# Graph attention on eight cores: four blocks of 256 rows, mask codes as fp8e5, masks as the stationary operand

**Trace summary.** One profiled execution on the slowest core, in us unless ns is written; L12 is line 12 of the kernel. 1 busy time (PEld: TensorE's weight loads), 2 busy tenths in 40 slices (PEclk: granted clock), 3 DMA queues, 4 the chain that ended last, 5 costly groups with the idle time before them and its releaser, 6 DMA issues.

```text
span 240.9 us, 4101 instructions; the slowest of 8 cores (235.4 to 240.9 us)
## 1 busy us (share of the span) xinstructions
PE 192.7 (80%) x1448; PEld 126.0 (52%) x1448; DVE 176.4 (73%) x408; ACT 173.0 (72%) x400; POOL 61.8 (26%) x58
## 2 busy tenths in 40 slices
PE   0697672974787469875699999998999999899980
PEld 0687652633654125542245455554555667688860
DVE  0133289999999899999999887389897531866424
ACT  2079909897660799997899198899995736799610
POOL 6000010599996004555300000002120100212101
PEclk9999887596575757999799999999999999999996
DMA  2999959866578878434478644624602000001000
GB/s 73 286 316 317 332 189 297 271 253 205 198 254 241 252 232 319 137 133 140 139 269 322 208 144 156 242 95 143 199 4 60 9 0 0 3 0 35 22 0 23
DMA packets 10804, 39.25 MB, mean 163 GB/s; under 512 B 1184, under 2 KB 3616, under 8 KB 10784
## 3 DMA queue, kind: packets, MB, share of 16 engines
q1 hardware_dynamic: 10784, 39.00, 49.1%
HBM read 38.47 MB, written 0.52 MB: 162 GB/s over the span
## 4 chain that ended last, share of the span: by engine, by line
PE 42%; DVE 24%; DMA 17%; issue 9%; ACT 4%; SPq 3%; DVEq 0%; POOLq 0%; POOL 0%
PE accA L430 19%; PE accC L430 18%; DMA adj<-adj 8%; DMA xT_all<-xT 8%; DVE V L606 6%; DVE T L723 4%; ACT above L510 3%; DVE C L625 3%; PE stat L388 3%; DVE WB L714 2%; DVE WD L715 2%; DVE C L636 2%; SPq L304 2%; DVE E L786 1%; SPq L301 1%
## 5 line engine op out<-in xcount | busy, mean ns | idle before, releaser
L510 ACT ACTIVATE above<-thr,dbig 128x384 fp8e4<-128x384 f32 (+1 forms) x192 | 88.3, 649 | 8.2 <-PE thr L411 5.3
L430 PE MATMUL accA<-T,WB 128*128 128x384 fp8e4 (+1 forms) x384 | 65.8, 316 | 4.4 <-DVE T L723 4.2
L430 PE MATMUL accC<-T,WD 128*128 128x384 fp8e4 (+1 forms) x384 | 65.0, 313 | 0.0
L430 PEld LDWEIGHTS accA<-T,WB 128*128 128x128 bf16 x384 | 35.9, 99 | 27.7 <-issue 10.7
L430 PEld LDWEIGHTS accC<-T,WD 128*128 128x128 bf16 x384 | 38.2, 100 | 19.3 <-issue 2.2
L606 DVE TENSOR_SCALAR V<-adj 128x1536 uint8<-128x1536 int32 (+1 forms) x48 | 46.2, 962 | 0.6 <-DMA adj<-adj 0.6
L723 DVE SCALAR_TENSOR_TENSOR T<-C,above 128x384 uint32<-128x384 uint32 x64 | 33.8, 570 | 10.0 <-ACT above L510 7.0
L871 POOL TENSOR_TENSOR WB<-WB 128x512 bf16<-128x512 f32 x16 | 24.8, 1549 | 35.8 <-DVE WD L715 26.1
L498 ACT ACTIVATE C<-accA,dbig 128x384 fp8e4<-128x384 f32 x64 | 30.8, 713 | 0.0
L636 DVE SCALAR_TENSOR_TENSOR C<-C,V 128x384 uint32<-128x384 uint32 x32 | 29.3, 916 | 0.0
L388 PE MATMUL stat<-C,WE 128*32 128x384 fp8e4 (+1 forms) x256 | 20.3, 425 | 8.8 <-DVE C L636 8.8
(11 more groups left out here) (118 smaller groups left out, 170.2 us busy)
## 6 DMA issues: line engine op xcount, KB each, us to landing
adj<-adj SPq DMA_DIRECT2D x32, 768.0 KB, 5.4
adj<-adj SPq DMA_DIRECT2D x16, 512.0 KB, 3.8
xT_all<-xT SPq DMA_DIRECT2D x8, 512.0 KB, 12.5
E<-x SPq DMA_DIRECT2D x2, 192.0 KB, 11.8
out<-E SPq DMA_DIRECT2D x2, 192.0 KB, 2.6
E<-x SPq DMA_DIRECT2D x1, 128.0 KB, 2.1
out<-E SPq DMA_DIRECT2D x1, 128.0 KB, 1.8
E<-WT SPq DMA_DIRECT2D x1, 64.0 KB, 1.9
```

The lines of the kernel that those rows point to most:

```text
L430: last = nc.tensor.matmul(acc[:, 0:BLOCKS[n]], weights[:, g * CH + c, :, part], chunk(masks[:, m % RT, :], m, c).bitcast(fp8), start=(g == ...
L510: last = nc.scalar.activation(chunk(above[:, m % NA, :], m, c).bitcast(fp8), thr[n % 2][:, 0:BLOCKS[n]], ACT.Relu, scale=-BIG, bias=dbig[: ...
```

**Starting point.**

| What | Value |
|---|---|
| time, median of 3 (lowest to highest) | 242.15 us (241.99 to 243.96) |
| the profiled execution: its span on the slowest core | 240.9 us (cores 235.4 to 240.9) |
| busy: PE, DVE, ACT, POOL | 192.7, 176.4, 173.0, 61.8 us |
| main matmuls (L430), all 768 | 65.8 + 65.0 us busy |
| stats matmuls of 384 columns (L388), 256 of them | 13.9 + 13.8 us busy |
| h for the products (L376), 128 matmuls | 13.6 + 11.6 us busy |
| ACT: above tests of 384 and 256 columns | 64.7 us / 128, 23.7 us / 64 |
| ACT: upper tests of 384 columns | 30.8 us / 64, 25.3 us / 48 |
| POOL: low halves, 32 of 512 elements | 24.8 + 20.8 us busy |
| DMA | 39.25 MB, mean 163 GB/s |

**Task.**

```python
h = input @ W                                    # input 8192 x 128, W 128 x 128
e = leaky_relu((h @ a_src)[:, None] + (h @ a_dst)[None, :], negative_slope=0.2)
valid = (adj > 0) & (h.sum(axis=1) != 0)[None, :]   # adj 8192 x 8192, int32
att = where(valid, softmax(where(valid, e, NEG), axis=1), 0.0)
L = valid.sum(axis=1)
attention = where(att >= 1e-4, att, 0.0) * L[:, None]
attention = where((att.max(axis=1) > 1e-4)[:, None], attention, 0.0)
out = layernorm(x + elu(h + attention @ h))
```

**Change tried.**

- The blocks are four of 256 rows, and a group has 8 chunks, so there are 32 steps of 2,048 columns per partition, where there were 48 of 1,536 or 1,024.
- At the start the fp32 matmuls have 4 columns, the projections alone. The constants are loaded from ScalarE's queue.
- The upper test is one ScalarE instruction of 512 columns for two blocks at once. VectorE makes none of these tests.
- The codes are fp8e5: valid is 0x78, lower 0x08. The stats read V once (count and one set of sums) and C once.
- The cut is one AND in place and one tensor_scalar with a constant, where there were two scalar_tensor_tensor.
- In the main matmuls the mask (128 nodes x 128 rows, fp8) is stationary, and high and low halves of one table together move (256 columns, bf16). Two 128-row tiles have an accumulator bank each, for both tables. VectorE adds the halves with a tensor_reduce; the copies and transposes of the accumulators are gone.
- Products: one VectorE instruction of 1,024 elements for 4 chunks, none on ScalarE. Low halves: even groups on GpSimd, odd ones on VectorE.
- 8 steps of stats precede the main matmuls of block 0; 10 more are in block 0's main loop, 8 in block 1's, 6 in block 2's.
- The end of a block works on each tile of 128 rows by itself; the elementwise steps that GpSimd made are on VectorE and ScalarE.

```diff
-BLOCKS = (384, 384, 256)
+BLOCKS = (256, 256, 256, 256)
-CH = 4
+CH = 8
-DVE_TESTS = 1
+PRODUCTS_FIRST = 6
+PRODUCTS_PER_UNIT = 2
+LOW_ON_POOL = tuple(p for p in range(NQ) if p % 2 == 0)
+MASKS_0 = (1, 2, 3, 4, 5, 8, 9, 10)
-UPPER = 0x40
-LOWER = 0x38
+LOWER = 0x08
...
# TensorE, start
-                    last = nc.tensor.matmul(trio_banks[t % len(trio_banks)][:, at:at + WIDE],
-                                            xT_all[:, k * P:(k + 1) * P], W_wide[:], start=True, stop=True)
+                    last = nc.tensor.matmul(d_banks[q % 2][:, c * NW:(c + 1) * NW], xT_all[:, k * P:(k + 1) * P],
+                                            wa_sb[:], start=True, stop=True)
...
# TensorE, stats
-                for reading, weights in ((fp8, WE4), (fp8e5, WE5)):
-                    for c in range(CH):
-                        last = nc.tensor.matmul(stat[c * SM:(c + 1) * SM, 0:BLOCKS[n]], weights[:, g * CH + c, :],
-                                                chunk(masks_of(k), k, c).bitcast(reading),
...
+                for side in range(2):
+                    for c in range(CH):
+                        source = V[:, k % NV, c, :] if side == 0 else masks_of(k)[:, c, :]
+                        at = c % 4 * SM
+                        last = nc.tensor.matmul(stat[at:at + SM, 0:BLK],
+                                                WS[:, g * CH + c, side * SM:(side + 1) * SM],
+                                                source.bitcast(fp8e5),
...
# TensorE, main
-                    for c in range(CH):
-                        for part in (HIGH, LOW):
-                            last = nc.tensor.matmul(
-                                acc[:, 0:BLOCKS[n]], weights[:, g * CH + c, :, part],
-                                chunk(masks[:, m % RT, :], m, c).bitcast(fp8),
...
+                for c in range(CH):
+                    for side, masks in ((B_SIDE, masks_of(m)), (D_SIDE, T2[:, m % RT])):
+                        first = g == 0 and c == 0 and side == B_SIDE
+                        last = nc.tensor.matmul(acc_of(j)[:, side * 2 * F:(side + 1) * 2 * F],
+                                                masks[:, c, t * P:(t + 1) * P].bitcast(fp8e5),
+                                                moving[:, g * CH + c, side, :],
+                                                start=first, stop=(g == NG - 1 and c == CH - 1),
+                                                skip_group_check=True)
...
# ScalarE
+                for c in chunks:
+                    last = nc.scalar.activation(C_pair[pair][:, c, :].bitcast(fp8), s_bank[:], ACT.Relu, scale=BIG,
+                                                bias=dbig[:, c:c + 1], saturate=False)
+                last.then_inc(upper_ready, 1)
...
# VectorE
+            def products(p):
+                dve.wait_ge(h_ready, p + 1)
...
+                vec.tensor_tensor(WBD[:, cols], h4, factor, ALU.mult).then_inc(products_made, 1)
...
-                for T, branch in ((T1, UPPER), (T2, LOWER)):
-                    last = vec.scalar_tensor_tensor(words(used(T[:, m % RT, :], m)), words(masks_of(m)), branch * WORD,
-                                                    words(used(above[:, m % NA, :], m)), ALU.bitwise_and, ALU.bitwise_and)
+                vec.tensor_tensor(words(masks_of(m)), words(masks_of(m)), words(above[:, m % NA]), ALU.bitwise_and
+                                  ).then_inc(cut_both, 1)
...
+                vec.tensor_scalar(words(T2[:, m % RT]), words(masks_of(m)), LOWER * WORD, None, ALU.bitwise_and
+                                  ).then_inc(cut_lower, 1)
...
+            def sum_acc(j):
...
+                vec.tensor_reduce(accS[:, j % TB], acc_of(j)[:].rearrange("p (s f h) -> p s f h", s=2, h=2), AX.X,
+                                  ALU.add).then_inc(acc_summed, 1)
...
# GpSimd
+            for p in LOW_ON_POOL:
+                pool.wait_ge(products_made, p + 1)
+                cols = slice(p * QUAD, (p + 1) * QUAD)
+                gp.tensor_tensor(halves[:, cols, :, :, LOW], WBD[:, cols], halves[:, cols, :, :, HIGH], ALU.subtract
+                                 ).then_inc(low_pool, 1)
```

More of the change, by code:

```diff
@@ L32 @@
 STEPS = NB * NG
+PAIR = 2 * BLK
+QUAD = 4
+NQ = NC // QUAD
 NADJ = 3
-NV = 3
+NV = 4
 NA = 3
@@ L39 @@
 XP = N // NXP
[L40 to L60, removed]
-DVE_TESTS = 1
+PER = XP // P
+NW = 4
+ADJ_BEHIND = {2: 0, 4: 1, 7: 2}
+V_BEHIND = {3: 0, 5: 1}
+C_BEHIND = {4: 0}
+MASKS_AT_MAX = 1
+MASKS_AT_EXPS = 0
+UP_EXPS = 4
+PRODUCTS_FIRST = 6
+PRODUCTS_PER_UNIT = 2
+LOW_ON_POOL = tuple(p for p in range(NQ) if p % 2 == 0)
+MASKS_0 = (1, 2, 3, 4, 5, 8, 9, 10)
+UP_HALVES_FIRST = 3
+UP_HALVES_0 = (4, 5, 6, 7, 8, 9, 10, 11)
+UP_HALVES_1 = (12, 13, 14, 15, 16, 16, 16, 16)
+AT_SUMS, AT_ROWS, AT_LOG, AT_THRESHOLD = 5, 6, 6, 6
+AT_SUM_ACC, AT_ELU, AT_ADD, AT_NORM, AT_OUT = 0, 1, 2, 3, 4
 THR = 1e-4
@@ L69 @@
 INF = 0x78
-UPPER = 0x40
-LOWER = 0x38
-U_UNIT, L_UNIT = 0.5, 1.0
-FROM_E4 = dict(upper=-0.5, lower=2.0, both=1.5)
-FROM_E5 = dict(upper=1.0, lower=-2.0, both=-1.0)
+LOWER = 0x08
+V_UNIT, U_UNIT, L_UNIT = 2.0 ** 15, 2.0 ** 13, 2.0 ** -13
+Z_LOG2 = 13
+CNT = V_UNIT / U_UNIT
 WORD = 0x01010101
@@ L107, in graph_attention @@
         xT_all = sb("xT_all", [P, N], fp32)
[L108 to L115, removed]
@@ new lines, in graph_attention @@
+        V = sb("V", [P, NV, CH, BLK], u8)
+        adj = sb("adj", [P, NADJ, CH * BLK], i32)
+        above = sb("above", [P, NA, CH, BLK], u8)
+        T2 = sb("T2", [P, RT, CH, BLK], u8)
+        WBD = sb("WBD", [P, NC, 2, F], fp32)
+        LOW, HIGH = 0, 1
+        halves = WBD[:].rearrange("p c s f -> p (c s f)").bitcast(bf16).rearrange(
+            "p (c s f h) -> p c s f h", s=2, f=F, h=2)
+        moving = WBD[:].rearrange("p c s f -> p (c s f)").bitcast(bf16).rearrange(
+            "p (c s m) -> p c s m", s=2, m=2 * F)
@@ L128, in graph_attention @@
+        WS = sb("WS", [P, NC, 2 * SM], bf16)
         s_row = sb("s_row", [P, ROWS], fp32)
         h_own = sb("h_own", [P, OWN, F], fp32)
[L131 to L138, removed]
+        xN = sb("xN", [P, OWN, F], fp32)
@@ L165, in graph_attention @@
-        thr = (thr0, thr1)
[L166 to L173, removed]
+        DB = sb("DB", [P, 2, NC], fp32)
+        D_SIDE, B_SIDE = 0, 1
@@ new lines, in graph_attention @@
+        small = sb("small", [P, 12, TB], fp32)
+        zl = sb("zl", [P, TB, 3], fp32)
+        bn = sb("bn", [P, TB, 6], fp32)
+        mv = sb("mv", [P, TB, 2], fp32)
+        vareps = sb("vareps", [P, TB], fp32)
+        rstd = sb("rstd", [P, TB], fp32)
+        minus_half = sb("minus_half", [P, 1], fp32)
+        s_bank, thr0, thr1, stat, acc0, acc1, acc2, acc3 = [
+            ps(b) for b in ("s_bank", "thr0", "thr1", "stat", "acc0", "acc1", "acc2", "acc3")]
+        thr = (thr0, thr1)
+        acc = (acc0, acc1, acc2, acc3)
@@ L241, in wait, with masks_until, masks_in, products_until @@
                 eng.wait_ge(semaphore, value)
[L243 to L273, removed]
         def block(k):
             return k // NG, k % NG
-        def chunk(ring, k, c):
-            b = BLOCKS[k // NG]
-            return ring[:, c * b:(c + 1) * b]
         def masks_of(k):
             n, g = block(k)
[L284 to L293, removed]
+            return C_pair[n // 2][:, g * CH:(g + 1) * CH, n % 2 * BLK:(n % 2 + 1) * BLK]
+        def masks_until(n, g):
+            if n < 0:
+                return NG
+            if n == 0:
+                return NG + (MASKS_0[g] if g >= 0 else 0)
+            return min(STEPS, masks_until(n - 1, NG - 1) + g + 1)
+        def masks_in(n, g):
+            return range(masks_until(n, g - 1), masks_until(n, g))
+        def products_until(n, g):
+            return NQ if n > 0 else min(NQ, PRODUCTS_FIRST + (g + 1) * PRODUCTS_PER_UNIT)
+        def products_in(n, g):
+            return range(products_until(n, g - 1), products_until(n, g))
+        def lows_before(p, pool):
+            return sum((q in LOW_ON_POOL) == pool for q in range(p))
+        def own(tab, n):
+            return tab[:, n * TB:(n + 1) * TB]
         blk = ctx.enter_context(nc.Block())
@@ new lines, in _, with group_h @@
+            for q in range(NXP):
+                pe.wait_ge(xT_loaded[q], 16)
+                if q == 0:
+                    rows_of_s(0)
+                wait(pe, sdz_copied, q - 1)
+                for c in range(PER):
+                    k = q * PER + c
+                    last = nc.tensor.matmul(d_banks[q % 2][:, c * NW:(c + 1) * NW], xT_all[:, k * P:(k + 1) * P],
+                                            wa_sb[:], start=True, stop=True)
+                last.then_inc(sdz_made, 1)
+            def group_h(p):
+                wait(pe, products_made, p - 1)
+                if 0 <= p - 2 < OWN // QUAD:
+                    pe.wait_ge(own_copied, p - 1)
+                for c in range(QUAD):
+                    k = p * QUAD + c
```

(218 more changed lines are left out.)

461 lines of the change are left out of this document (172 added, 289 removed).

**Estimate beforehand.** VectorE was taken to set the pace up to about 120 us, then TensorE, in the kernel before. Start 75, TensorE work 138, block 0 balance 4, block changes 6 and end 7 gave 230 us, range 222 to 242.

**Outcome.** Change in run time: +17.3%.

The changed kernel takes 284.67 us (median; 283.26 to 285.45) against 242.34 us for the kernel before in the same job: a ratio of 1.173, with a 95% interval of 1.166 to 1.179. The profiled execution has a span of 282.2 us. It is 17% slower, where 5% faster was forecast. In some executions the cores of one die show a lower clock and take some per cent longer; all times and ratios here are of the other executions.

The account below looks back on a forecast made before the run.

Parts of the forecast that it names:

- a start of the main matmuls near 75 us: Block 0's main matmuls, begun by 88.5 us before, were to begin near 75 us, taking 13 of 18 us gain.
- the wait at a block change: Between blocks, after the main matmuls begin: 6 us added for waits at three block changes.
- The sum: Whole kernel: 75 + 138 + 4 + 6 + 7 = 230 us.
- the start, taken as fixed: Ahead of the main matmuls: x^T and tables counted as a fixed start, set against the 18 us gain.
- The main matmuls stayed at 109 ns each: Main matmuls: 1,024 at 109 ns, the same columns as before, about 112 us, no gain expected.
- the strongest way to a slower kernel: Main matmuls: unhidden weight loads add 16 us; start gains only 5; about 250 us. Slower by over 1%: chance 0.12.
- The cut became cheaper: VectorE's cut, before two 570 ns instructions per 1,536 columns, gets cheaper and keeps VectorE under TensorE's load after the start.
- Beginning the main matmuls after 8 large steps instead of 20 small ones: Ahead of block 0's main matmuls: VectorE step work falls from 40 to 22 us; 13 of the 18 us taken.
- 138 us of work and 10 of waiting: From 75 us: TensorE's 112 main, about 14 stats, about 12 h; plus 4 for block 0's balance, 6 for block changes.
- ScalarE at 52 us in block 0: Block 0's loop near balance: VectorE about 50 us, ScalarE about 52, TensorE about 45; 4 us added for it.

**Why the prediction was wrong.**

The forecast was 230 us, from a start of the main matmuls near 75 us and TensorE busy almost without a break behind it; 284.67 us were measured, against 242.34. Waits, busy times and starts below are those of the one profiled core of each kernel.

**Main cause: the wait at a block change, which the forecast put at 6 us for three.** The changed kernel completes the next block's row sums in group 5 of 8 (counted from 0) and has ScalarE copy them in group 5 too, ahead of its above tests (against the threshold) of group 6; its logarithm of their mantissas stands likewise before the tests of group 7. ScalarE works in order, so it stood idle 30.8 us for the sums and 17.1 us for the mantissas, and TensorE 33.1 us, most of it in turn, for the masks that VectorE cuts by these tests. The kernel before had the copy in group 13 of 16, three to four of its half-size groups behind the last step of the sums, and stood 5.18 and 2.88 us there. With the copy and the logarithm one group later, and nothing else changed, the kernel took 260.04 us, 24.6 us less, and TensorE's wait fell to 14.3 us. About a third of the gain is the clock: TensorE was busy 8.5 us less with the same instructions, at a mean granted clock of 0.96 instead of 0.91, and idle 17.1 us less. The Trainium skill, "PSUM — Partial Sum Buffer", section "Engine vs sequencer instructions", states that ScalarE's queue is strictly first in, first out; the 14.10 us in which ScalarE stood before the copy with tests of its own ready behind it agree. The sum added up each engine's load and never asked in which order ScalarE meets its waits; that is the step that failed.

**Second: the start, taken as fixed.** The forecast counted the start before the tables as it was. The first main matmul came at 91.9 us instead of 75, and two parts of the diff made most of that.
- The constants went from SyncE's queue, ahead of x^T, to ScalarE's queue, and the last of them now landed 13.7 us after issue instead of 3.1. With the constants put back there, the kernel took 277.60 us, 7.1 us less. The Trainium skill, "DMA: Bandwidth & Descriptors", section "Issuing engines are not separate DMA queues", states that loads of all issuing engines run on the same 16 DMA engines and interleave; the trace agrees, since blocks of x^T and of the adjacency words, of 512 and 1,024 KB, were in flight in those 13.7 us. Whether the other queue or the large loads ahead of them counts was not separated.
- The projections went from 131 columns to 4, which seems to remove work. They took 27.3 us, 213 ns a matmul, at the lower of TensorE's two clock levels all the way, while the kernel before went from its slow beginning to 112 ns (six in 0.67 us, from 16.51 to 17.18 us). With 128 columns they took 16.4 us and the kernel 276.5 us, 8.2 us less.

**What held.** The main matmuls stayed at 109 ns each, so the strongest way to a slower kernel that the forecast named, weight loads that no longer hide, at 125 ns each, did not come about: the kernel became slower for other reasons. The cut became cheaper and VectorE's load fell by 20.7 us. Beginning the main matmuls after 8 large steps instead of 20 small ones was forecast to bring 13 us, and brought 12.1: with all three losses mended they began at 77.5 us, against 89.6 before.

**What was too bright even so.** With the three mended the kernel took 245.32 us, still 1.35% over the kernel before, and not 230. From first to last main matmul it needs 158.2 us, where 148 were forecast and the kernel before needs 143.4. TensorE is busy 142.8 us of them and idle 15.4, where the forecast had 138 us of work and 10 of waiting; in the kernel before it is busy 134.4 us of that stretch. So work was shifted there, not saved: 8 of 32 steps are made ahead of the main matmuls, a quarter of the adjacency words, where it was 20 of 48 steps, 47% of them, and h for 8 of 16 sets of 4 chunks, where it was 13. (That this work makes up the difference was read from the program, and not tried by itself.) ScalarE is part of the remainder: 28 us of its tests left out gave 238.30 us, 7.0 us less, half of it among the main matmuls, where the idle time fell to 11.5 us. The forecast had ScalarE at 52 us in block 0, level with VectorE, and took no account that the tests left over make block 1 run at 5.1 us a group against TensorE's 4.2. What makes up the remaining 6.9 us over the forecast's 148 (154.9 us with the lighter ScalarE) was not isolated.

The three losses are separate: the three edits together gave 39.35 us, and singly 24.6, 7.1 and 8.2, in sum 39.9 us.

**What to carry to other kernels.**

When a loop hands a result from one block to the next, write down for the engine that works in order what it waits for and what stands behind that wait; a copy placed in the same iteration as the last contribution to it stalls everything behind it, however low the engine's busy share is. Sums of the engines' loads bound a schedule from below and say nothing of that. And treat the start as part of the change: small loads that the first instruction needs were cheap from the head of the queue of the large ones and dear from another, and work made ahead of a stage that is begun earlier comes back inside it.

**What was not expected of the hardware.**

- Sixty-four pairs of fp32 matmuls with 4 moving columns, issued without a gap for 27.3 us and shown as busy for 20.00 of 20 us, ran at 213 ns each throughout. The 16 matmuls of 128 columns behind them took 3.76 us, and 3.39 us in the kernel with the constants first (212 ns each). With 128 moving columns in place of 4 the same number of weight loads and matmuls ran at 112 ns after the first 16. With fewer columns the stretch was 10.9 us longer.
- The printed clock did not show it: the stretch from 20 to 40 us is printed with a clock of 1.00 in the changed kernel, as is 20 to 34 us with 128 columns. The time between starts tells the two apart there, the printed share does not (PE, PEld, DVE, ACT, POOL, clock, DMA share, GB/s):

```profile
20.00:40.00 20.00, 20.00 (x95) 20.00 (x96) 3.34 (x9) 17.42 (x31) 0.00 (x0) 1.00 0.48 171
```

- A stall can be paid for twice. After 4.76 us of waiting the main matmuls of group 6 in block 0 began at 213 ns each, and the stretch is printed with a granted clock of 0.50. Not every stall is: after 2.11 us of waiting, at 147.43 us, they came at 109 ns from the first. The stretch behind the longer wait:

```profile
137.70:141.50 3.80, 3.77 (x18) 2.84 (x19) 2.89 (x3) 0.95 (x2) 0.00 (x0) 0.50 0.58 162
```
